# Attention of a small vision transformer: order of the value products, eight exponential slots, and a new order in four engines

## The edit

PT gets eight slots in place of four, so the exponentials of one image no longer wait for the image's own value products. The blocks 2 and 3 (the second group of heads, both key halves) move into the next period and stand side by side; blocks 0 and 1 stay in their period, side by side in the second period of a pair, apart in the first. The lists of TensorE, VectorE and ScalarE get separate orders for the first (`jj == 0`) and the second period of a pair. The conditions on `jj` move out of `nx`, `nx2`, `nx3`, `nx4`, and the pieces get names; they compute what they did.

```diff
-U = tb("U", [128, NBUF * KCH * NPATCH])
-patch = U[:, :].rearrange("p (n c t) -> p n c t", n=NBUF, c=KCH)
+U = tb("U", [128, 2 * 4 * HEADS * 32 + 8 * W2])
+patch = U[:, 0:NBUF * KCH * NPATCH].rearrange("p (n c t) -> p n c t", n=NBUF, c=KCH)
-PT = U[0:TT, NV:NV + 4 * W2].rearrange("p (r c) -> p r c", r=4)
+PT = U[0:TT, NV:NV + 8 * W2].rearrange("p (r c) -> p r c", r=8)
...
@@ VectorE, period @@
-        smx(0)
-        smx(1)
-        nx3(0, "stats23")
-        nx4(1, "stats01")
-        smx(2)
-        nx3(0, "aggr")
-        smx(3)
-        if O:
...
-        smx(4)
-        smx(5)
-        nx2(0, "qlo")
-        nx2(1, "klo")
-        smx(6)
-        if O:
...
-        smx(7)
-        if S:
...
-        nx(1, "V")
+        if jj == 0:
+            smx(0)
+            smx(1)
+            nx3("stats23")
+            smx(2)
+            smx(3)
+            out_norm()
+            smx(4)
+            smx(5)
+            smx(6)
+            smx(7)
+            split_max()
+            residual()
+            nx3("aggr")
+            nx2("qlo")
+        else:
+            smx(0)
+            smx(1)
+            smx(2)
+            out_norm()
+            smx(3)
+            nx4("stats01")
+            smx(4)
+            smx(5)
+            nx2("klo")
+            smx(6)
+            residual()
+            smx(7)
+            split_max()
+            nx("V")
@@ ScalarE, period @@
-                    act.wait_ge(values_summed, START + 4 * s_img + v // 2 - 1)
-                nc.scalar.activation(PT[:, v % 4, :], bank(T_BANK + v % 2, TT, W2), ACT.Exp,
+                    act.wait_ge(values_summed, START + 4 * s_img + v // 2 - 3)
+                nc.scalar.activation(PT[:, v, :], bank(T_BANK + v % 2, TT, W2), ACT.Exp,
-        nx(0, "yT")
-        negmax()
-        if O:
...
-        expo(0)
-        expo(1)
-        expo(2)
-        expo(3)
-        nx(0, "qhi")
-        nx(1, "khi")
-        expo(4)
-        if O:
...
-        expo(5)
-        expo(6)
-        expo(7)
+        if jj == 0:
+            nx("yT")
+            negmax()
+            out_copy()
+            expo(0)
+            expo(1)
+            expo(2)
+            expo(3)
+            out_turned()
+            expo(4)
+            nx("qhi")
+            expo(5)
+            expo(6)
+            expo(7)
+        else:
+            negmax()
+            out_copy()
+            expo(0)
+            expo(1)
+            expo(2)
+            nx("khi")
+            expo(3)
+            out_turned()
+            expo(4)
+            expo(5)
+            expo(6)
+            expo(7)
@@ TensorE, period @@
-        def values(img, vb, vj, w):
+        def products(img, vb, vj, w):
-                    PT[0:K, 2 * (w % 2) + i // 2, (i % 2) * NT:(i % 2 + 1) * NT],
+                    PT[0:K, 2 * w + i // 2, (i % 2) * NT:(i % 2 + 1) * NT],
...
+        def values(w):
+            if T:
+                products(si, sb_, sj, w)
+
+        def late_values(w):
+            if O:
+                products(n - 2, ob, oj, w)
-        scores(0)
-        nx2(0, "tr")
-        if O:
-            values(n - 2, ob, oj, 3)
-        scores(1)
-        negmax()
-        nx2(1, "k")
-        scores(2)
-        nx2(0, "q")
-        tscores(0)
-        tscores(1)
-        scores(3)
-        to_tokens()
-        scores(4)
-        tscores(2)
-        tscores(3)
-        if T:
-            values(si, sb_, sj, 0)
-        scores(5)
-        tscores(4)
-        to_channels()
-        tscores(5)
-        scores(6)
-        if T:
-            values(si, sb_, sj, 1)
-        tscores(6)
-        nx(1, "v")
-        project()
-        scores(7)
-        tscores(7)
-        if T:
-            values(si, sb_, sj, 2)
+        if jj == 0:
+            nx2("tr")
+            scores(0)
+            scores(1)
+            negmax()
+            late_values(2)
+            late_values(3)
+            scores(2)
+            scores(3)
+            tscores(0)
+            tscores(1)
+            to_tokens()
+            scores(4)
+            tscores(2)
+            nx2("q")
+            tscores(3)
+            scores(5)
+            tscores(4)
+            scores(6)
+            to_channels()
+            values(0)
+            scores(7)
+            tscores(5)
+            project()
+            tscores(6)
+            values(1)
+            tscores(7)
+        else:
+            scores(0)
+            negmax()
+            late_values(2)
+            late_values(3)
+            scores(1)
+            tscores(0)
+            scores(2)
+            tscores(1)
+            to_tokens()
+            scores(3)
+            tscores(2)
+            nx2("k")
+            scores(4)
+            to_channels()
+            tscores(3)
+            tscores(4)
+            scores(5)
+            nx("v")
+            scores(6)
+            tscores(5)
+            project()
+            tscores(6)
+            scores(7)
+            values(0)
+            values(1)
+            tscores(7)
```

More of the change, by code:

```diff
@@ L706, in smx, with nx, nx2, nx3 @@
                                          AX.X).then_inc(scores_reduced, 1)
-                def nx(j, slot):
-                    if P and j == jj:
+                def nx(slot):
+                    if P:
                         prep(gp + 1, p + 1, 1 - b, slot)
-                def nx2(j, slot):
-                    if P2 and j == jj:
+                def nx2(slot):
+                    if P2:
                         prep(gp + 2, p + 2, b, slot)
-                def nx3(j, slot):
-                    if P3 and j == jj:
+                def nx3(slot):
+                    if P3:
@@ L718, in nx3, with nx4 @@
                         prep(gp + 3, p + 3, 1 - b, slot)
-                def nx4(j, slot):
-                    if P4 and j == jj:
+                def nx4(slot):
+                    if P4:
                         prep(gp + 4, p + 4, b, slot)
-                smx(0)
-                smx(1)
-                nx3(0, "stats23")
-                nx4(1, "stats01")
-                smx(2)
-                nx3(0, "aggr")
-                smx(3)
-                if O:
[L731 to L738, removed]
@@ L761, in period, with out_norm @@
-                nx(1, "V")
+                def out_norm():
+                    if O:
+                        dve.wait_ge(out_tokens, START + n - 1)
+                        src = bank(R_BANK, TT, 512).rearrange("p (x e) -> p x e", e=32)
+                        nc.vector.reciprocal(rec[:, :], src[:, :, HD]).then_inc(out_sums_inverted, 1)
+                        dve.wait_ge(out_sums_inverted, START + n - 1)
+                        dve.wait_ge(out_normedT, START + n - 2)
+                        nc.vector.tensor_tensor(on[:, :, :].rearrange("p q (x e) -> p (q x) e", e=HD), src[:, :, 0:HD],
+                                                rec[:, :].unsqueeze(2).to_broadcast([TT, 2 * HEADS, HD]),
+                                                ALU.mult).then_inc(out_normed, 1)
@@ new lines, in residual @@
+                def residual():
+                    if O:
+                        dve.wait_ge(projected, START + n - 1)
+                        dve.wait_ge(att_bias_in, START + gp)
+                        tile0 = p * 4 + (2 * jj - 4)
+                        nc.vector.tensor_tensor(H[:, ds(tile0, 2), :], H[:, ds(tile0, 2), :],
+                                                bank(R_BANK, TT, 2 * DIM).rearrange("p (a d) -> p a d", a=2),
+                                                ALU.add).then_inc(att_added, 1)
@@ new lines, in split_max @@
+                def split_max():
+                    if S:
+                        dve.wait_ge(scores_reduced, START + 8 * n + 8)
+                        dve.wait_ge(negmaxT, START + n)
+                        high, low = M2[:, :, 96:96 + 2 * HEADS:2], M2[:, :, 97:97 + 2 * HEADS:2]
+                        nc.vector.tensor_scalar(high.bitcast(f32r), mx[:, :, :], -1.0, None, ALU.mult).then_inc(negmax_high, 1)
+                        dve.wait_ge(negmax_high, START + n + 1)
+                        nc.vector.scalar_tensor_tensor(out=low, in0=mx[:, :, :], scalar=-1.0, in1=high,
+                                                       op0=ALU.mult, op1=ALU.subtract).then_inc(negmax_split, 1)
@@ L1120, in period @@
-                negmax()
-                if O:
-                    act.wait_ge(values_summed, START + 4 * (n - 2) + 4)
-                    act.wait_ge(out_tokens, START + n - 2)
-                    nc.scalar.activation(oraw[:, :], bank(O_BANK, 128, W2), ACT.Identity).then_inc(out_copied, 1)
-                expo(0)
-                expo(1)
-                expo(2)
-                expo(3)
-                nx(0, "qhi")
-                nx(1, "khi")
-                expo(4)
-                if O:
-                    act.wait_ge(out_normedT, START + n - 1)
-                    act.wait_ge(projected, START + n - 2)
```

(14 more changed lines are left out.)

## The computation

```python
qkv = (layernorm(h) @ qkv_w + qkv_b).reshape(B, NTOK, 3, HEADS, hd)
q, k, v = qkv.transpose(2, 0, 3, 1, 4)
attn = softmax(einsum('bhnd,bhmd->bhnm', q, k) * scale, axis=-1)
o = einsum('bhnm,bhmd->bhnd', attn, v).transpose(0, 2, 1, 3).reshape(B, NTOK, DIM)
h = h + (o @ proj_w + proj_b)
h = h + (gelu(layernorm(h) @ fc1_w + fc1_b) @ fc2_w + fc2_b)
```

## The kernel as it stood

| | before |
|---|---|
| time, median of 3 runs | 7582.57 us (7580.26 to 7588.63) |
| the profiled execution's own time | 7589.94 us |
| its span in the trace | 7588.1 us |
| PE busy | 6817.8 us (90%) |
| PEld busy | 5226.2 us (69%) |
| DVE busy | 5619.5 us (74%) |
| ACT busy | 4213.3 us (56%) |
| chain that ended last, shares | PE 73%, DVE 8%, issue 7%, SPq 5%, ACT 4% |

### Profiler output for the unedited kernel

One profiled execution on the slowest core, in us unless ns is written; L12 is line 12 of the kernel. 1 busy time (PEld: TensorE's weight loads), 2 busy tenths in 40 slices (PEclk: granted clock), 3 DMA queues, 4 the chain that ended last, 5 costly groups with the idle time before them and its releaser, 6 DMA issues.

```text
span 7588.1 us, 211891 instructions
## 1 busy us (share of the span) xinstructions
PE 6817.8 (90%) x62893; PEld 5226.2 (69%) x62894; DVE 5619.5 (74%) x18268; ACT 4213.3 (56%) x8643; POOL 2498.7 (33%) x2251
## 2 busy tenths in 40 slices
PE   8999999998999999899999989999999069999654
PEld 8877777676777776677777667777767058887633
DVE  1278888787888877788888778888878878887544
ACT  0067766665776665567676657667766035554400
POOL 0022222263222225422222352222226744443622
PEclk9999999999999999999999999999999579999555
DMA  6644444303444440244444114444420000000011
GB/s 217 202 124 118 118 120 120 84 0 98 118 118 119 120 114 2 63 119 119 119 118 118 34 30 119 118 119 119 119 65 0 12 0 0 0 0 0 2 51 50
DMA packets 565778, 623.12 MB, mean 82 GB/s; under 512 B 84150, under 2 KB 515814, under 8 KB 565670
## 3 DMA queue, kind: packets, MB, share of 16 engines
q1 hardware_dynamic: 565670, 621.82, 29.2%
HBM read 400.77 MB, written 220.66 MB: 82 GB/s over the span
## 4 chain that ended last, share of the span: by engine, by line
PE 73%; DVE 8%; issue 7%; SPq 5%; ACT 4%; DVEq 1%; POOL 1%; DMA 1%; ACTq 0%; POOLq 0%
PE ps L1347 13%; PE ps L1322 11%; PE ps L1362 10%; PE ps L1469 5%; PE ps L1271 4%; DVE mx L704 4%; PE ps L1478 3%; PE ps L1395 3%; PE ps L1380 3%; PE ps L1294 3%; SPq L448 3%; PE ps L1289 2%; PE ps L1287 2%; ACT U L1173 2%; PE ps L1521 2%
## 5 line engine op out<-in xcount | busy, mean ns | idle before, releaser
L704 DVE TENSOR_REDUCE mx<-ps 99x2 f32<-99x394 f32 x4096 | 2260.2, 562 | 258.0 <-PE ps L1322 212.0
L1117 ACT ACTIVATE U<-ps 99x396 f32<-99x396 f32 x4096 | 1940.3, 500 | 719.7 <-PE ps L1347 698.8
L482 POOL TENSOR_TENSOR rstd<-ve,half 99x4 f32<-99x4 f32 x704 | 721.3, 1025 | 3796.4 <-DVE ve L675 3090.2
L1322 PE MATMUL ps<-QK 96*99 96x198 f32 x8192 | 1741.8, 295 | 59.4 <-DVE mx L704 37.0
L1322 PEld LDWEIGHTS ps<-QK 96*99 96x99 f32 x8192 | 1089.6, 167 | 671.1 <-issue 533.1
L1347 PE MATMUL ps<-QK 112*99 112x198 f32 x8192 | 1433.4, 277 | 19.4 <-ACT QK L1107 9.5
L1347 PEld LDWEIGHTS ps<-QK 112*99 112x99 f32 x8192 | 1020.7, 166 | 353.7 <-ACT U L1117 164.4
L1362 PE MATMUL ps<-U 99*32 99x198 f32 (+1 forms) x16384 | 1114.5, 344 | 0.7
L1107 ACT ACTIVATE QK<-ps 32x792 fp32r<-32x792 f32 x512 | 421.4, 823 | 422.0 <-PE ps L1335 422.0
L748 DVE TENSOR_TENSOR H<-H,ps 99x256 f32 (+1 forms) x512 | 215.7, 421 | 541.5 <-PE ps L1395 541.5
L1478 PE MATMUL ps<-w,U 128*99 128x128 f32 x4096 | 489.0, 273 | 0.0
(11 more groups left out here) (171 smaller groups left out, 11290.6 us busy)
## 6 DMA issues: line engine op xcount, KB each, us to landing
parts_d<-parts SPq DMA_DIRECT2D x256, 792.0 KB, 3.3
QK<-parts_d SPq DMA_DIRECT2D x1536, 99.0 KB, 2.3
QK<-parts_d SPq DMA_DIRECT2D x3072, 49.5 KB, 2.1
U<-in_patches SPq DMA_DIRECT2D x128, 588.0 KB, 3.7
GB<-gbe_d SPq DMA_DIRECT2D x64, 99.0 KB
out_h<-OB SPq DMA_DIRECT2D x64, 99.0 KB
out_h<-OB SPq DMA_DIRECT2D x64, 97.0 KB
out_h<-OB SPq DMA_DIRECT2D x128, 1.0 KB
```

Of the source, the lines that this page charges most:

```text
L482: nc.gpsimd.tensor_tensor(rstd[:, b, :], ve[:, b, :], half[:, :], ALU.pow).then_inc(s_pw, 1)
L704: nc.vector.reduce_max(mx[:, qt, 2 * t:2 * t + 2], bank(S_BANK + u % 2, TT, W2).rearrange("p (e m) -> p e m", e=2)[:, :, 0:VT], AX.X).then ...
L1117: nc.scalar.activation(PT[:, v % 4, :], bank(T_BANK + v % 2, TT, W2), ACT.Exp, scale=SCALE).then_inc(probs_ready, 1)
L1322: last = nc.tensor.matmul(ps[0:TT, S_BANK + u % 2, e * NT:(e + 1) * NT], QK[0:96, b, t, 0, jj * NT + qt * TT:jj * NT + (qt + 1) * TT], QK[ ...
```

## Forecast, written ahead of the run

TensorE was taken to bound attention. Three fewer returns from value blocks a pair, 0.6 to 0.95 us, over 256 pairs would take 150 to 245 us off 7582, giving 7385 us, between 7270 and 7540.

## Timing with the edit

The kernel now needs 4.8% less time.

| | before, run beside it | after |
|---|---|---|
| time, median of 4 runs | 7584.69 us (7580.26 to 7588.63) | 7220.33 us (7219.42 to 7220.73) |
| ratio | | 0.952, 95% interval 0.9503 to 0.9536 |
| span of the profiled execution | 7588.1 us | 7218.9 us |

The account below looks back on a forecast made before the run.

Parts of the forecast that it names:

- TensorE as the bound, and faster: In attention, TensorE is busy 395.40 of 400 us while VectorE and ScalarE have room; faster by over 0.2%: chance 0.81.
- The price of a join: Behind value blocks, three fewer returns to full-height products a pair, 0.2 to 0.32 us each, 150 to 245 us in all.
- I expect these waits not to grow: TensorE's waits, some tenths of a microsecond a pair, should not grow, as eight slots let the exponentials run ahead.
- 0.21 us of a wait: TensorE's wait for the folded maximum, given as an example of tenths of a microsecond lost a pair.
- that gap: TensorE's wait for the folded maximum, 0.21 us, where the joined late blocks would stand.
- The slower case named: VectorE blocks earlier on turned output, second period: 0.4 us in 512 periods, joins give 115 us, about 7670 us; slower 0.13.

## Looking back

### Why the prediction was right in direction and too small

**Main cause.** The gain of 364 us (7584.69 to 7220.33) has two parts. About 202 us come from joining value blocks, that is from letting two follow each other without a score tile between: with the three joins a pair taken apart by one score tile each, and all else as in the changed kernel, the time was 7429.16 us. About 163 us come from the order around them, at 7429.16 against 7591.93 beside it. What it had to gain was mainly waits: in the old order, with no join, shortening the two operations that TensorE waited for behind the turned maxima (the transposition of VectorE's row maxima, which the transposed score tiles need) took 128 us by itself. The two operations are VectorE's work up to its first maximum of a period and ScalarE's copy of the turned maxima.

**TensorE as the bound, and faster: right.** TensorE stays the limit, with 399.81 of 400 us busy after. But the 395.40 of before was read as a full engine. The records overlap, and at least about 0.5 us of wait a pair of images (128 us over 256 pairs) was inside that busy time. It shows when starts are compared: the turned maxima stepped 0.49 us in one period and 0.17 in the other. The Trainium skill, "Perfetto Trace Analysis", section "Identifying the Most-Contended Engine", says that the busy share of matmuls is no good measure of headroom, and to use the arithmetic done as a share of the peak and the busy share of weight loads instead. The traces agree for the weight loads: they went from 288.93 to 318.34 us of such a stretch while matmuls hardly moved.

**The price of a join: right in size, only in part for the reason given.** The prediction put a join at 0.2 to 0.32 us, three a pair, 150 to 245 us. Measured were 0.27 us and 202 us. It took the 0.32 us of idle weight load behind a block for the price; in truth two blocks get 0.137 us shorter when joined (0.946 to 0.81), and the rest is in the neighbours, which the prediction did not count: a score tile between two blocks steps 0.36 us, one between score tiles 0.19. That the sum came out the same is luck. The Trainium skill, "TensorEngine Tiling (Array Packing)", section "Key Properties", says that a change of the tiling mode, though not of the tile, drains TensorE. The trace agrees with a cost at each change: four products into four 32-row parts, then full height, 0.32 us of idle weight load behind. It does not show that the mode is the cause: the score tile behind a block steps 0.27 us, and so does one behind the full-height projection of the output. What only blocks show is the step ahead of them: a score tile that follows another steps 0.28 us before a block and 0.19 before that projection.

**"I expect these waits not to grow": the step that failed.** The prediction saw only 0.21 us of a wait, noted rightly that the late blocks would stand in that gap, and then set the gain there at zero: its likeliest 200 us were the joins alone. The waits behind the turned maxima were worth 128 us by the run that shortened them, and the order as a whole 163 us. The stretch from the turned maxima to the first transposed score tile had a floor of 1.25 to 1.33 us before, from ScalarE's copy of 0.82 us and its hand-overs, in which TensorE has, by estimate from its steps where nothing holds it up, about 0.9 and 1.05 us of work. After, the joined late pair puts 0.81 us there, and the stretch has 1.64 and 1.41 us of TensorE's steps in it. Besides that, in the first period of a pair the third score tile waited for VectorE. The late value blocks need neither of these results, so they are the work to put there. Between the last score tile of a second period and the third of the next, two value blocks stood before, each alone; now four stand there, in two joined runs.

**The slower case named: a wait of the right kind, blamed on the wrong thing.** The prediction feared that VectorE would block too early on the turned output. The earlier division helps: with TensorE's new order and the old lists on VectorE and ScalarE the time was 7644.04 us, above the kernel before. Against the changed kernel a pair takes 1.64 us longer; by the trace 0.53 us of it is TensorE waiting for the division, which comes one maximum later, and 0.61 us is the split of the maxima, which comes behind the residual. The new order of TensorE needs the other two lists.

**The joins were not free to take.** With only blocks 2 and 3 (the second group of heads) moved into the next period and joined, in the old order, the gain was 46 us for two joins, against 155 by count (0.3 us each): the step in which the third score tile waits for VectorE grew by 0.32 us a pair, and in the second period the two blocks got no shorter, because the second waited for ScalarE's last exponential. So the 202 us hold for the new order, not for joins as such.

**What stays open.** Where the 163 us of the order split into old waits gone, new small waits and fewer changes between score tiles and other products was not run separately. The traces give an estimate: take for each piece the shortest mean step that it shows in any of the eight kernels between the same kinds of neighbours, and count what a step has above that as waiting. A pair then has 1.16 us of waiting before, 0.61 with the joins taken apart and 0.69 after; the shortest steps add up to 15.96, 15.89 and 15.00 us. By this estimate the order took away almost only waits, and the joins shortened TensorE's own steps. With the late pair joined in the old order the shortest steps add up to 15.35 us, but the waiting to 1.58.

### What to carry to other kernels

Price a change of the array's use by the steps of the neighbours too, and look for waits in the starts of records where an engine is called 99% busy. When a full engine is given time back, ask which chain through another engine will take it: work that depends on no fresh result belongs into that chain's shadow. Orders on several engines are one design: half of a good one was worse than the old one.

### What was not expected of the hardware

Shortening one of two waits that lie side by side gave nothing: with VectorE's sum cut from 0.69 to 0.29 us the time was 0.9999 of before. A score tile of the same shape stepped 0.19, 0.27 or 0.36 us by its neighbours: between score tiles, behind a value block or the projection of the output, and between two value blocks. A value block of eight records costs 0.473 us alone, and two that follow each other 0.81 us.
